# Mixture results scattered to slots and added by scatters, in place of gathers by GpSimd

**Profile.** How to read it: one execution, slowest core, us unless ns; L and a number is a source line. 1 busy time by engine, 2 the same in 40 slices (tenths; PEclk the granted TensorE clock), 3 DMA queues, 4 the chain that set the end, 5 groups by cost and what they waited for, 6 DMA issues and landing times.

```text
span 1379.0 us, 25439 instructions
## 1 busy us (share of the span) xinstructions
PE 1200.6 (87%) x6796; PEld 1002.6 (73%) x6797; DVE 533.1 (39%) x1848; ACT 587.4 (43%) x1584; POOL 429.0 (31%) x538
## 2 busy tenths in 40 slices
PE   4999999999459999998489999999964999999940
PEld 3777887776248888886368787887753999999940
DVE  1346767756522222222045566666662000000013
ACT  1645556553024444444187667677521222222210
POOL 1005545555610000000656567675331000000036
PEclk9988989997669999999599889999755999999975
DMA  5442333322254444544333323332104556555544
GB/s 212 128 152 97 114 110 114 115 95 85 88 190 154 155 153 153 155 155 141 112 90 108 88 89 115 98 95 89 55 15 127 179 179 189 176 181 179 186 142 140
DMA packets 119664, 179.25 MB, mean 130 GB/s; under 512 B 16192, under 2 KB 84800, under 8 KB 119232
## 3 DMA queue, kind: packets, MB, share of 16 engines
q1 hardware_dynamic: 101376, 134.11, 31.0%
q0 software_dynamic: 15360, 41.96, 9.6%
q10 hardware_dynamic: 2880, 2.62, 0.6%
HBM read 121.36 MB, written 57.28 MB: 130 GB/s over the span
## 4 chain that ended last, share of the span: by engine, by line
PE 77%; POOL 6%; ACT 5%; issue 4%; SPq 3%; DMA 3%; DVE 1%; POOLq 1%; ACTq 0%; DVEq 0%
PE ps L934 32%; PE ps L1142 9%; PE ps L977 9%; PE ps L928 7%; PE ps L965 7%; PE ps L1059 6%; PE ps L1116 5%; PE ps L985 4%; POOL arena L413 2%; ACT arena L570 2%; POOL lists L400 2%; SPq L302 1%; ACT probs L489 1%; SPq L255 1%; ACT probsT L489 1%
## 5 line engine op out<-in xcount | busy, mean ns | idle before, releaser
L391 POOL TENSOR_TENSOR ypos<-yrow,zeros 128x8 uint32<-128x8 uint32 (+1 forms) x17 | 3.7, 215 | 549.1 <-DMA ys<-qT 281.9
L489 ACT ACTIVATE probsT<-ps 128x512 f32<-128x512 f32 x200 | 120.2, 601 | 79.2 <-PE ps L985 41.6
L934 PEld LDWEIGHTS ps<-attnT,arena 128*128 128x128 f32 x1184 | 146.2, 195 | 6.9 <-issue 1.9
L934 PE MATMUL ps<-attnT,arena 128*128 128x128 f32 x1184 | 147.0, 278 | 2.5 <-DMA arena<-in_w 1.5
L965 PEld LDWEIGHTS ps<-vv,probsT 128*128 128x128 f32 x1024 | 132.4, 201 | 21.9 <-issue 19.3
L934 PE MATMUL ps<-arena,gat 128*128 x584 | 140.6, 384 | 0.0
L1142 PE MATMUL ps<-arena,probsT 128*128 x576 | 136.2, 379 | 0.0
L965 PE MATMUL ps<-vv,probsT 128*128 128x17 f32 x1024 | 135.3, 268 | 0.1
L901 DVE COPY qT<-ps 128x256 f32<-128x256 f32 x36 | 15.3, 424 | 258.6 <-PE ps L1142 258.6
L934 PEld LDWEIGHTS ps<-arena,gat 128*128 128x128 f32 x584 | 105.7, 191 | 12.3
L621 ACT ACTIVATE probsT<-ps 128x512 f32<-128x512 f32 x74 | 44.2, 597 | 160.5 <-PE ps L1142 154.6
(11 more groups left out here) (206 smaller groups left out, 2113.6 us busy)
## 6 DMA issues: line engine op xcount, KB each, us to landing
arena<-in_w SPq DMA_DIRECT2D x152, 256.0 KB, 2.8
gat<-lists SPq DMA_DIRECT2D x191, 128.0 KB, 2.0
ys<-probsT SPq DMA_DIRECT2D x72, 256.0 KB, 2.2
arena<-in_we SPq DMA_DIRECT2D x16, 768.0 KB, 4.4
arena<-in_w SPq DMA_DIRECT2D x16, 512.0 KB, 3.7
ys<-zeros SPq DMA_DIRECT2D x39, 128.0 KB, 2.1
ys<-qT SPq DMA_DIRECT2D x36, 128.0 KB, 2.4
ctxk<-in_ctx SPq DMA_DIRECT2D x32, 128.0 KB, 2.3
```

The lines of the kernel that those rows point to most:

```text
L489: return act.activation(dst, src, ACT.Copy)
L934: mm = pe.matmul(dst, lhs(c), rhs(c), start=c == 0, stop=c == KC - 1)
```

**Old kernel.**

- median of three runs: 1381.42 us (1365.15 to 1383.85)
- profiled execution, its own time: 1380.95 us
- its span: 1379.0 us
- PE busy: 1200.6 us, 87%
- DVE / ACT / POOL busy: 533.1 / 587.4 / 429.0 us
- chain that ended last: PE 77%, POOL 6%, ACT 5%, issue 4%, SPq 3%, DMA 3%
- DMA: 179.25 MB, mean 130 GB/s

**Reference program.**

```python
# first mixture
combine = (one_hot(tki, E) * tkw[..., None]).sum(1)          # top 8 of 32
g = silu(einsum('th,eih->tei', h, w_gate)); u = einsum('th,eih->tei', h, w_up)
routed = einsum('tei,ehi->th', g * u * combine[:, :, None], w_down)
# second mixture
w, idx = top_k(probs, 2)                                     # top 2 of 8
h = silu(einsum('btd,edf->betf', xn, W1)); y = einsum('betf,efd->betd', h, W2)
out = einsum('bte,betd->btd', wdense, y) + res
# the whole
x = x + xattn0(layernorm(x), ctx); x = x + ffn0(layernorm(x))
x = x + xattn1(layernorm(x), ctx, mask); x = x + ffn1(layernorm(x))
```

**Modification.** Each row of a list now carries, behind its 256 features, what the result needs. For the first mixture these are 32 pairs of weight and slot, one pair for each expert; the slot is token times 8 plus the rank among its picks. For the second they are the token number and 8 weights. VectorE makes these columns while routing, and holds the pair of the tile's expert during the expert stage. It scales a tile's result as it leaves PSUM, and POOL scatters it: in the first mixture to the tensor slots, two scatters for a pair of tiles, in the second with an adding scatter to acc1, which SyncE has filled with the residual rows during the second attention. The second attention reads a tile's eight slot rows by one direct load of 1 MB, and TensorE sums them with the identity; the diagonals and all gathers are gone. At the end one copy from DRAM to DRAM, acc1 to the output, replaces the gathers, the additions and 16 stores. The tables of result rows and the tensor ys are gone as well. The core of the diff:

```diff
-        lists = [nc.dram_tensor(f"lists{l}", [e * CAP + P, D], F32, kind="Internal").ap() for l, e in enumerate((E0, E1))]
-        ys = [nc.dram_tensor(f"ys{l}", [t * P, D], F32, kind="Internal").ap() for l, t in enumerate((T0, T1))]
+        ROWS = (ROW0, ROW1)
+        lists = [nc.dram_tensor(f"lists{l}", [e * CAP + Q * P, ROWS[l]], F32, kind="Internal").ap() for l, e in enumerate((E0, E1))]
+        slots = nc.dram_tensor("slots", [SLOTS, D], F32, kind="Internal").ap()
+        acc1 = nc.dram_tensor("acc1", [NT * P + P, D], F32, kind="Internal").ap()
...
+            by_token = slots[0:NT * P * TOP0, :].rearrange("(n k) d -> n (k d)", k=TOP0)
+
+            def slot_rows(t, odd):
+
+                wait(sp, "comb_mm", t - 1)
+                sp.dma_start(gat0[odd].rearrange("p k d -> p (k d)"), by_token[bass.ds(t * P, P), :]).then_inc(sem(f"xin{odd}"), 16)
...
                             n = E1 * FC * D // NT
                             sp.dma_start(arena[:, bass.ds(i * n + W2AT, n)], a["w2"][:, bass.ds(i * n, n)]).then_inc(sem("we_in1"), 16)
+                    if l == 1 and on[3] and (not isinstance(i, int) or i > -2):
+                        slot_rows(i + 3, 1 - odd)
+                    if l == 1 and on[-3]:
+                        sp.wait_ge(sem("xh"), i - 2)
+                        sp.dma_start(acc1[bass.ds((i - 3) * P, P), :], xr(i - 3)).then_inc(sem("base1"), 16)
...
-                            p = q * 2 + j
-                            load(p + 4, j)
-                            row = sp.snap(p * (2 * P))
-                            sp.wait_ge(sem("y_c0"), p + 1)
-                            sp.dma_start(ys[0][bass.ds(row, 2 * P), :].rearrange("(t r) d -> r t d", r=P),
-                                         yo0[j].rearrange("p (t d) -> p t d", d=D)).then_inc(sem(f"y_st0_{j}"), 16)
-
-                    sp.wait_ge(sem("ey_mm0"), n * 2)
+                            load(q * 2 + j + 4, j)
+
+                    for j in range(2):
+                        sp.wait_ge(sem(f"hin0_{j}"), n * 32 + 64)
+                        sp.wait_ge(sem(f"y_st0_{j}"), n * 32)
+                    sp.wait_ge(sem("eg_mm0"), n * 2 + 1)
+                    slot_rows(0, 0)
+                    slot_rows(1, 1)
...
-                        row = sp.snap(t * P)
-                        sp.wait_ge(sem("y_c1"), t + 1)
-                        sp.dma_start(ys[1][bass.ds(row, P), :], yo1).then_inc(sem("y_st1"), 16)
+                    sp.wait_ge(sem("y_st1"), n * 16)
 
             contexts(0)
             experts(0)
             contexts(1)
             experts(1)
 
-            with sp.Fori(0, NT) as t:
-                sp.wait_ge(sem("fin"), t + 1)
-                sp.dma_start(out[bass.ds(t * P, P), :], xr(t)).then_inc(sem("out_st"), 16)
-            sp.wait_ge(sem("out_st"), 16 * NT)
+            sp.dma_start(out.rearrange("(p r) d -> p (r d)", p=P), acc1[0:NT * P, :].rearrange("(p r) d -> p (r d)", p=P)).then_inc(sem("out_st"), 16)
+            sp.wait_ge(sem("out_st"), 16)
...
-                                            in_=hs[l][odd], in_offset=None).then_inc(sem(f"scat{l}"), 16)
-
-            def gather0(t, odd):
-
-                index(ypos[:, odd * 8:odd * 8 + TOP0], yrow[0][:, bass.ds(t * 8, TOP0)])
-                for k in range(TOP0):
-                    pool.indirect_dma_start(out=gat0[odd][:, k, :], out_offset=None, in_=ys[0],
-                                            in_offset=bass.IndirectOffsetOnAxis(ap=ypos[:, odd * 8 + k:odd * 8 + k + 1], axis=0)).then_inc(sem(f"gath0_{odd}"), 16)
-
-            def gather1(t):
-
-                for k in range(TOP1):
-                    pool.indirect_dma_start(out=gat1[:, t * TOP1 + k, :], out_offset=None, in_=ys[1],
-                                            in_offset=bass.IndirectOffsetOnAxis(ap=ypos[:, t * 8 + k:t * 8 + k + 1], axis=0)).then_inc(sem(f"gath1_{t // 2}"), 16)
...
-                        if not isinstance(i, int) or 1 < i + 4 < NT:
-                            pool.wait_ge(sem("comb_mm"), i + 3)
-                            gather0(i + 4, odd)
                 tiles(pool, body)
 
-            def results(l):
-
-                pool.wait_ge(sem(f"yrow{l}"), 1)
-                pool.wait_ge(sem(f"tables{l}"), 1)
-                n = pool.value_load(rounds[l][0:1, 0:1], min_val=1, max_val=ROUNDS[l])
-                if l == 0:
+            def experts0():
+                pool.wait_ge(sem("tables0"), 1)
+                n = pool.value_load(rounds[0][0:1, 0:1], min_val=1, max_val=ROUNDS[0])
+                with pool.Fori(0, n) as q:
                     for j in range(2):
-                        pool.wait_ge(sem(f"hin0_{j}"), n * 32 + 64)
-                        pool.wait_ge(sem(f"y_st0_{j}"), n * 16)
-                    pool.wait_ge(sem("eg_mm0"), n * 2 + 1)
-                    pool.wait_ge(sem("ehT_mm0"), n * 2 + 2)
-                    pool.wait_ge(sem("ehT_c0"), n * 2 + 2)
-                else:
-                    pool.wait_ge(sem("hin1"), n * 16 + 48)
-                    pool.wait_ge(sem("y_st1"), n * 16)
-                    pool.wait_ge(sem("ehT_mm1"), n + 2)
-                    for k in range(2):
-                        pool.wait_ge(sem(f"w1h_in{k}"), n * 16 * KC + 2 * 16 * KC)
+                        pool.wait_ge(sem("y_c0"), q * 2 + j + 1)
+                        pool.tensor_tensor(scrap[:, j:j + 1], zeros[:, 0:1], zeros[:, 0:1], ALU.add).then_inc(sem(f"sent0_{j}"), 1)
+                        for k in range(2):
+                            pool.indirect_dma_start(out=slots, out_offset=bass.IndirectOffsetOnAxis(ap=ids0[:, 2 * j + k:2 * j + k + 1], axis=0),
+                                                    in_=yo0[j][:, k * D:(k + 1) * D], in_offset=None).then_inc(sem(f"y_st0_{j}"), 16)
+
+            def experts1():
+                pool.wait_ge(sem("tables1"), 1)
+                n = pool.value_load(rounds[1][0:1, 0:1], min_val=1, max_val=ROUNDS[1])
+                pool.wait_ge(sem("base1"), 16 * NT)
+                with pool.Fori(0, n) as t:
+                    pool.wait_ge(sem("y_c1"), t + 1)
+                    pool.tensor_tensor(scrap[:, 2:3], zeros[:, 0:1], zeros[:, 0:1], ALU.add).then_inc(sem("sent1"), 1)
+                    pool.indirect_dma_start(out=acc1, out_offset=bass.IndirectOffsetOnAxis(ap=ids1[:, 0:1], axis=0),
+                                            in_=yo1, in_offset=None, compute_op=ALU.add).then_inc(sem("y_st1"), 16)
 
             attention(0)
-            results(0)
-            gather0(0, 0)
-            gather0(1, 1)
+            experts0()
             attention(1)
-            results(1)
-            index(ypos[:], yrow[1][:])
-            for t in range(NT):
-                gather1(t)
+            experts1()
...
-                    if on[3] and l == 1:
-                        diagonals(i + 3)
...
-                def diagonals(t):
-
-                    wait(act, "comb_mm", t)
-                    for k in range(TOP0):
-                        x = act.activation(diag[:, k, :], ident, ACT.Copy, scale=wtop[0][:, bass.ds(t * 8 + k, 1)])
-                    x.then_inc(sem("diag"), 1)
-
-                if l == 1:
-                    diagonals(0)
...
-                        act.wait_ge(sem("ey_mm0"), p + 1)
-                        act.wait_ge(sem(f"y_st0_{j}"), q * 16)
-                        copy(yo0[j], ps[6 + j][:]).then_inc(sem("y_c0"), 1)
...
-                link(dve.tensor_scalar(comb[:], comb[:], wsum[:, 1:2], ROUTE_SCALE, ALU.mult, ALU.mult))
+                wait(dve, "scat0", (t - 1) * (16 * TOP0))
+                row = hrows[odd][:, D:].rearrange("p (e n) -> p e n", n=2)
+                dve.tensor_scalar(row[:, :, 0], comb[:], wsum[:, 1:2], ROUTE_SCALE, ALU.mult, ALU.mult)
+                link(dve.tensor_scalar(above[0][:, 0:E0], rep, -BIG, None, ALU.is_equal))
+                for n in range(5):
+                    link(add(above[1 - n % 2][:, 0:E0], above[n % 2][:, 0:E0], above[n % 2][:, 1 << n:E0 + (1 << n)]))
+                link(dve.tensor_scalar(row[:, :, 1], above[1][:, 0:E0], con[:, bass.ds(t + C_SLOT, 1)], None, ALU.add))
...
-                e = eq[:, 0:topn, 0:en]
-                if l == 1:
-                    wait(dve, "xh", t + 2 if t_next else t + 1)
-                link(dve.tensor_tensor(e, posm[:, 1:2, 0:en].to_broadcast([P, topn, en]),
-                                       top[:, 2, 0:topn].unsqueeze(2).to_broadcast([P, topn, en]), ALU.is_equal))
-                link(mul(e, e, comb[:, 0:en].unsqueeze(1).to_broadcast([P, topn, en])))
-                link(dve.tensor_reduce(wtop[l][:, bass.ds(t * 8, topn)], e, AX.X, ALU.add))
...
-                first = startr[:, 0:en].unsqueeze(1).to_broadcast([P, NT, en])
-                pk, rk = (x[l][:].rearrange("p (t e) -> p t e", e=en) for x in (picks, ranks))
-                yp = ywide[:, 0:NT * en].rearrange("p (t e) -> p t e", e=en)
-                link(mul(yp, pk, first))
```

(127 more changed lines are left out.)

67 lines of the change are left out of this document (31 added, 36 removed).

**Predicted.** TensorE was taken to bound the kernel where tiles are in flight, with time to gain at the seams: 1381 - 33 (tail) - 14 (seam) - 3 (second attention) + 12 (loop) = 1343 us, range 1318 to 1378 us.

**Effect.** Change in run time: +7.6%.

The kernel after takes 1487.03 us (median of four runs, 1474.99 to 1505.63) beside 1377.22 us for the kernel before: a ratio of 1.076, 95% interval 1.070 to 1.083. Two of its four runs (1497.58 and 1505.63 us) fell in a slower state of the chip with a lower clock, and the ratio compares the fast runs. It is slower by 7.6%, where 1343 us were forecast. The profiled execution has a span of 1473.4 us, 94.4 us more than before.

What follows compares the result with a forecast made beforehand.

Steps and rivals of the forecast that it cites:

- the loop's term: First mixture's loop: POOL's two scatters per pair just fit; output-buffer cycle and VectorE's work cost 0.17 us a pair, 12 us lost.
- the cycle of the output buffer: First mixture's loop: buffer rewritten every second pair, 6.67 us, after scaling, two issues, landing and waits, about 6.8 us.
- VectorE's order: First mixture's loop: VectorE scales, holds weights, loads registers before the copy TensorE waits for; within the 0.17 us a pair.
- The tail: End of kernel, after the last copy: 52.6 us shrink to 18 to 20 us, 33 us gained.
- the copy of 2 MB from DRAM to DRAM: Kernel's tail: the one final copy, read and written, taken as 13 us.
- The seam after the first mixture: Before the second attention: two scatters and a 1 MB load, about 11 us, replace 16 gathers, 20 us; 14 us gained.
- The further 5 us: Seam after the first mixture: the next tiles' gathers vanish too, counted within the 14 us gain.
- The second attention: TensorE already busy 98.56 of 100 us, so removing ScalarE's diagonals and POOL's gathers gains only about 3 us.
- its strongest rival: First mixture's loop: scatters land in some 5.5 us, pairs take 4.6 us, loop loses 91 us; a slower kernel had 0.10.

**Why the prediction was wrong.**

The kernel came out 7.6% slower, at 1487 us against 1377 us, where 1343 us and a range of 1318 to 1378 us had been forecast. **The main cause is the first mixture's loop, in which VectorE now reads weight and slot of a pair out of the input buffer, behind its other work: a round of two pairs went from 6.83 to 10.17 us, 117 us over the loop. With these reads and their register loads left out, and every scatter kept, a round took 7.15 us.** The second cause is the first attention, 32 us longer, in which new instructions of VectorE stand ahead of rows that TensorE waits for, and TensorE's clock is lower. With both away, in a kernel that leaves out the weights, it took 1349.5 us, 1.6% less than the kernel before. With all work kept, but weights and slots loaded apart, the register loads issued earlier and the ranks made later, it took 1392.4 us, 2.3% more than the kernel before (1.2 to 3.3%).

- **The loop was judged by the wrong buffer.** The step that failed is the loop's term: the forecast looked at the cycle of the output buffer (scaling, two scatters by POOL, landing, 6.8 us for two pairs) and put it, VectorE's new work included, at 0.17 us a pair, a loss of 12 us, where 117 us were measured, 1.7 us a pair. (It also read 3.33 us a pair off the kernel before; the loop has 3.41.) That cycle does fit: with all 144 scatters in place and the weights never read, a round was 7.15 us, 0.3 us over before. What was not followed is the input buffer. Before, it was free when TensorE had transposed its rows. Now it is free only after scaling (0.9 us), slot numbers, register load and two small copies, 2.4 us in all after the product; the load that waits for it needs another 3.6 us from there to TensorE, and the transposes and products 3.9 us more. That makes the 10.0 us that the chain of waits shows.
- **VectorE's order was named but not priced.** The forecast said that VectorE scales, holds weights and loads registers before the copy that TensorE waits for, and gave it no term of its own. With the weights loaded separately, so that no buffer was held, a round still took 8.95 us; there the chain of waits runs through those instructions and TensorE's product in at least one pair of each round looked at, and in the other through them too or through TensorE's own transposes and products. So of the 3.3 us a round, 1.2 went with the held buffer, 1.8 with VectorE's reads and their place in its order, and 0.3 are the rest. About 0.4 of the 3.3 us came with the clock: the median round took 9.76 us, the mean one 10.17, as in 15 of the 35 rounds TensorE's granted clock was below 1.00 (down to 0.79); the loop's mean was 0.94, against 1.00 before and with the reads left out.
- **The first attention was not in the sum at all.** The change takes three instructions of 0.42 us out of VectorE's step and puts seven short dependent ones in, 1.8 to 2.8 us from the first to the last. But the three stood where VectorE had time, and the seven stand between the routing and the normalised rows, which now begin 3.7 us after the reciprocal of the weights' sum instead of 1.2 us (medians). TensorE then waited 1.1 us in each of ten steps of the stretch from 60 to 300 us. With the seven moved one step later, the first attention took 274 us instead of 321. Of the six profiles with the change, the three with the seven in their first place show 321 to 328 us at a granted clock of 0.84 or 0.85 in that stretch, and the three with them later 271 to 283 us at 0.90 to 0.96.
- **The tail was right in mechanism and a little small.** It went from 52.6 to 13.7 us, 39 us gained where 33 had been taken. The term that was most off is the copy of 2 MB from DRAM to DRAM, 8.3 us against 13.
- **The seam after the first mixture gained 8 us, not 14.** In the six profiles with the change the gain was 5 to 12 us. The part that was priced came out: two scatters and a 1 MB load in place of 16 gathers (20 us) had been put at 11 us, and from the start of the last scatter to the first sums of slot rows were 9.6 us (800.9 to 810.4); from the loop's last copy of activations to the first rstd of the second attention, the scale factor of its layer norm, it took 24.4 us instead of 33.3. The further 5 us, taken for the next tiles' gathers that vanish too, did not show: from there to the first reciprocal were 47.2 us before and 48.2 after.
- **The second attention gave little, as forecast.** TensorE was busy 98.56 of 100 us before and 100 after. Its length in the six profiles with the change was 289 to 304 us, against 298 before, so removing POOL's gathers and ScalarE's diagonals there shows no gain beyond that spread.

The forecast had named a slower kernel of about 1422 us as its strongest rival, with scatters that land late. The direction was there, but not the mechanism: scatters landed in 3.0 us at the median, near the 3.1 us of the forecast's own sum.

Moving the release of an input buffer by a few microseconds is dear because the load that follows it costs little less when it is small: the 160 KB loads of list rows landed in 2.3 us at the median, 2.78 us in the chain above, and the 32 KB loads of weights and slots, in the kernel that loaded them apart and issued the register loads earlier, still in 1.9 us. Before, most of this time was hidden; now it stands in the cycle. The Trainium skill's page "DMA: Bandwidth & Descriptors", section "Anatomy of one DMA — SWDGE (gpsimd) path", states for transfers issued by GpSimd a fixed part of about 2 us, whatever their size. The trace agrees for POOL's scatters of 128 KB, none of which landed in under 2.4 us; the list rows are loaded by SyncE, on another path.

What stays open is the clock. Over the first attention, TensorE's busy time times its granted clock is 251 to 255 us in all seven profiles (before 284.8 us at 0.88, after 305.2 at 0.83, with the ranks moved 272.8 at 0.92). By this estimate the 32 us lost there are 12 us more idle time (16.2 against 4.3) and 20 us of work done at the lower clock, and the kernel with the ranks moved is 15 us faster there than the kernel before by 3 us of idle time and 12 us of clock. What set the clock is not shown: it went with the long chain in three profiles against three, but within the kernel after not with the idle time (2.6 us of 80 idle at 0.79, 4.5 of 80 at 0.94).

**What to carry to other kernels.**

When a change makes a second engine read a buffer, follow that buffer's release around the loop: from the last reader through the next load to the first use. Do it for every buffer the change touches, not only for the one that carries the new output. An engine that is busy 40% of the time can still set the pace if what it adds stands ahead of the one copy that the busiest engine waits for; put work that nobody waits for, such as numbers for a later scatter, into the step's idle stretch. Data that is wanted late and rows that are wanted early should not share a buffer.

**What the hardware showed that was not expected.**

- A register load in VectorE's stream is not free, and issuing it ahead hid it only half the time. It took 0.53 us by itself, with 0.9 to 1.0 us idle from the instruction before to the copy that used the registers, and VectorE was idle 63.9 us ahead of these copies between 440 and 790 us. Issued ahead of the wait for a product it took 0.72 us and held the scaling back by 0.5 to 0.7 us in every other pair; in the pairs between, the scaling began 0.03 us after the product. The Trainium skill, in "DMA: Bandwidth & Descriptors", section "Latency and other measured facts", gives a floor of about 600 ns for such a load; the trace is near it.
- Short pauses of TensorE came with a lower granted clock: 11.8 us idle in 240 us, in pieces of about 1 us, at a mean clock of 0.85, against 0.90 to 0.96 in the four profiles with less than 2.5 us idle. The stage lost about three times the length of the pauses; that the pauses caused the lower clock is not shown.
- POOL issues one scatter of 128 rows of 1 KB every 1.27 us (0.97 busy, 0.30 between). The adding scatter takes 1.56 us and lands in 4.8 us at the median, the last one in 3.7 us.
